# A graph layer on one core: TensorE gathers two of 13 tiles, SyncE eleven tiles row by row, and a tile's counts become one column

### Which function is being tuned?

```python
h = relu(layernorm(x))
hW = einsum('nd,tdf->tnf', h, W_edge) + b_edge[:, None, :]
msg = hW[etypes, src]
seg = dst * T + etypes
counts = segment_sum(ones(E), seg, N * T)
agg = segment_sum(msg / counts[seg][:, None], dst, N)
hN = einsum('nd,tdf->tnf', h, W_node) + b_node[:, None, :]
out = x + relu(hN[ntypes, arange(N)] + agg)
```

### What does the change do?

PE gathers tiles 0, 7, 13, 20, 26, ... (117 in all). SyncE gathers tiles 75, 140, ..., 725 (11), each as 128 DMAs of one row, whose addresses it loads sixteen at a time into registers; they go into two buffers of their own. POOL keeps 654. ACT issues the stores that SyncE issued, and loads the sources of each PE tile with a DMA of its own. A tile's count matmul takes the one-hot (padded to 128 columns) as the weights and one column of ones; a group's columns are copied out by ACT, turned by one matmul and copied again. Cut to its core:

```diff
-PE_EVERY = 7
-PE_TILES = 112
+PE_EVERY = 13
+PE_OF = 2
+PE_TILES = 120
+SP_GROUP = 16
+SP_FIRST = 75
+SP_EVERY = 65
+    PE_AT = [(PE_EVERY * i + PE_OF - 1) // PE_OF for i in range(G_TILES + PICK_GROUP)]
+    SP_TILES = list(range(SP_FIRST, NT - 24, SP_EVERY))
...
             with sp.If(unordered < 1):
-                for b in range(NB):
-                    n = NROW if b == LAST else P
-                    sp.wait_ge(s_final, b + 1)
-                    sp.dma_start(out[b * P:b * P + n], outb[0:n, b % 2]).then_inc(s_stored[b % 2], 16)
...
+                for i, t in enumerate(SP_TILES):
+                    if i >= 2:
+                        sp.wait_ge(s_tile, SP_TILES[i - 2] + 1)
+                    for e in range(0, P, SP_GROUP):
+                        half = e // SP_GROUP % 2 * SP_GROUP
+                        sp.reg_load(src_reg[half:half + SP_GROUP], sp_src[i:i + 1, e:e + SP_GROUP])
+                        for q in range(SP_GROUP):
+                            row = sp.snap(src_reg[half + q], min_val=0, max_val=N - 1)
+                            sp.dma_start(rows_sp[e + q:e + q + 1, i % 2], table[ds(row, 1), :]).then_inc(s_sprow[i % 2], 16)
...
             def load_sources(g):
...
+                for q in range(PICK_GROUP):
+                    lo = PE_AT[g * PICK_GROUP + q] * P
+                    assert lo + P <= E
+                    view = bass.AP(src.tensor, src.offset + lo, [[0, P], [1, P]])
+                    act.dma_start(src_b[:, g % 2, q * P:(q + 1) * P], view).then_inc(s_srcb[g % 2], 16)
...
+            def columns_out(c):
                 act.wait_ge(s_tile, end_of_group(c))
                 if c >= 1:
+                    act.wait_ge(s_colsT, c)
+                q = row_of_group(c) + first_of_group(c) - (COUNT_OFF + STEP * c)
+                n = end_of_group(c) - first_of_group(c)
+                nc.scalar.activation(cols[:, q:q + n], p_count[:, q:q + n], ACT.Copy).then_inc(s_cols, 1)
...
+            def store(b):
+                n = NROW if b == LAST else P
+                act.wait_ge(s_final, b + 1)
+                act.dma_start(out[b * P:b * P + n], outb[0:n, b % 2]).then_inc(s_stored[b % 2], 16)
...
-                nc.tensor.matmul(p_count[:, 0:WIN], lhsT=one_col[:, P - 1 - u:2 * P - 1 - u], rhs=onehot[:, t % ONEHOTS],
-                                 start=t == first_of_group(c), stop=t == end_of_group(c) - 1).then_inc(s_tile, 1)
+                nc.tensor.matmul(p_count[:, u:u + 1], lhsT=onehot[:, t % ONEHOTS], rhs=ones[:, 0:1],
+                                 start=True, stop=True).then_inc(s_tile, 1)
+
+            def columns_turned(c):
...
+                nc.tensor.matmul(to[:, 2 * P:2 * P + WIN], lhsT=cols[:], rhs=ident_b[:, 0:WIN], start=True, stop=True).then_inc(s_colsT, 1)
...
-                if u == 40:
+                if u == COUNT_OFF + STEP + 1:
+                    columns_turned(b)
+                if u == COUNT_OFF + STEP + 3:
                     counts(b)
```

More of the change, by code:

```diff
@@ L57, in gnn_program @@
     STEP = P // PACE
-    G_TILES = min(PE_TILES, ((NT - 16) // PE_EVERY) // PICK_GROUP * PICK_GROUP)
+    G_TILES = min(PE_TILES, ((NT - 16) * PE_OF // PE_EVERY) // PICK_GROUP * PICK_GROUP)
     G_GROUPS = G_TILES // PICK_GROUP
-    PERIOD = PICK_GROUP * PE_EVERY
     BW = SPAN * T
@@ L69, in gnn_program @@
     table = nc.dram_tensor("h_table", (N, 3 * D), BF16, kind="Internal").ap()
+    PE_AT = [(PE_EVERY * i + PE_OF - 1) // PE_OF for i in range(G_TILES + PICK_GROUP)]
     def by_pe(t):
-        return t % PE_EVERY == 0 and t // PE_EVERY < G_TILES
+        return t in PE_AT[:G_TILES]
+    SP_TILES = list(range(SP_FIRST, NT - 24, SP_EVERY))
+    assert not [t for t in SP_TILES if by_pe(t)]
     def pool_tiles_before(t):
-        return t - min(-(-t // PE_EVERY), G_TILES)
-    POOL_TILES = [t for t in range(NT) if not by_pe(t)]
+        return t - len([s for s in PE_AT[:G_TILES] if s < t]) - len([s for s in SP_TILES if s < t])
+    POOL_TILES = [t for t in range(NT) if not by_pe(t) and t not in SP_TILES]
     def last_tile_of_bank(k):
@@ L140, in gnn_program @@
         rows_pe = sb("rows_pe", [P, ROWS_PE, 3, D], BF16)
-        onehot = sb("onehot", [P, ONEHOTS, WIN], BF16)
+        rows_sp = sb("rows_sp", [P, 2, 3 * D], BF16)
+        sp_src = sb("sp_src", [len(SP_TILES), P], I32)
+        onehot = sb("onehot", [P, ONEHOTS, P], BF16)
         src_b = sb("src_b", [P, 2, PICK_GROUP * P], I32)
@@ L178, in gnn_program @@
         ones = sb("ones", [P, P], BF16)
-        one_col = sb("one_col", [P, 2 * P - 1], BF16)
+        ident_b = sb("ident_b", [P, P], BF16)
+        cols = sb("cols", [P, P], BF16)
         one_f = sb("one_f", [P, 1], F32)
@@ L300, in gnn_program @@
         s_rows = sem("s_rows")
+        s_cols = sem("s_cols")
+        s_colsT = sem("s_colsT")
+        s_spsrc = sem("s_spsrc")
+        s_sprow = [sem(f"s_sprow{k}") for k in range(2)]
         s_ct = sem("s_ct")
@@ L386, in _ @@
                                      dst[E - P:E - P + 1].rearrange("(r e) -> r e", e=1)).then_inc(s_first, 16)
+            sp.dma_start(sp_src[:], bass.AP(src.tensor, src.offset + SP_FIRST * P, [[SP_EVERY * P, len(SP_TILES)], [1, P]])).then_inc(s_spsrc, 16)
             sp.wait_ge(s_flag, 1)
@@ L389, in _ @@
             with sp.If(unordered < 1):
-                for b in range(NB):
-                    n = NROW if b == LAST else P
-                    sp.wait_ge(s_final, b + 1)
-                    sp.dma_start(out[b * P:b * P + n], outb[0:n, b % 2]).then_inc(s_stored[b % 2], 16)
-                for k in range(2):
-                    sp.wait_ge(s_stored[k], 16 * ((NB + 1 - k) // 2))
+                src_reg = [sp.alloc_register(f"src{u}") for u in range(2 * SP_GROUP)]
+                sp.wait_ge(s_table, 16 * N_TAB)
+                sp.wait_ge(s_spsrc, 16)
+                for i, t in enumerate(SP_TILES):
[7 more added lines that the diff above has]
+                            sp.dma_start(rows_sp[e + q:e + q + 1, i % 2], table[ds(row, 1), :]).then_inc(s_sprow[i % 2], 16)
             with sp.Else():
+                sp.wait_ge(s_spsrc, 16)
                 def store(b, row, n):
@@ L422, in _ @@
                            allow_small_or_imprecise_dtypes=True).then_inc(s_const, 1)
-            nc.gpsimd.memset(one_col[:], 0.0)
+            nc.gpsimd.memset(ident_b[:], 1.0)
+            nc.gpsimd.memset(onehot[:, :, WIN:P], 0.0)
             nc.gpsimd.iota(iota_w[:], [[1, WIN]], base=0, channel_multiplier=0,
@@ L430, in _ @@
             pool.wait_ge(s_const, N_CONST - 3)
-            nc.gpsimd.memset(one_col[:, P - 1:P], 1.0).then_inc(s_const, 1)
+            nc.gpsimd.affine_select(out=ident_b[:], in_=ident_b[:], compare_op=ALU.is_equal, fill=0.0, base=0,
+                                    pattern=[[-1, P]], channel_multiplier=1).then_inc(s_const, 1)
             nc.gpsimd.memset(ones[:], 1.0).then_inc(s_const, 1)
@@ L495, in load_sources @@
             def load_sources(g):
[L496 to L500, removed]
+                for q in range(PICK_GROUP):
[3 more added lines that the diff above has]
+                    act.dma_start(src_b[:, g % 2, q * P:(q + 1) * P], view).then_inc(s_srcb[g % 2], 16)
             def sources_to_half(g):
-                act.wait_ge(s_srcb[g % 2], 16 * (g // 2 + 1))
+                act.wait_ge(s_srcb[g % 2], 16 * PICK_GROUP * (g // 2 + 1))
                 if g >= 2:
@@ L590, in rows_out, with counts_out @@
                 if i >= ROWS_PE:
-                    act.wait_ge(s_tile, PE_EVERY * (i - ROWS_PE) + 1)
+                    act.wait_ge(s_tile, PE_AT[i - ROWS_PE] + 1)
                 nc.scalar.activation(rows_pe[:, i % ROWS_PE], p_rows.rearrange("p (k d) -> p k d", k=3), ACT.Copy).then_inc(s_rows, 1)
-            def counts_out(c):
+            def columns_out(c):
                 act.wait_ge(s_tile, end_of_group(c))
                 if c >= 1:
+                    act.wait_ge(s_colsT, c)
+                q = row_of_group(c) + first_of_group(c) - (COUNT_OFF + STEP * c)
+                n = end_of_group(c) - first_of_group(c)
+                nc.scalar.activation(cols[:, q:q + n], p_count[:, q:q + n], ACT.Copy).then_inc(s_cols, 1)
+            def counts_out(c):
+                act.wait_ge(s_colsT, c + 1)
+                if c:
                     act.wait_ge(s_cnt, c)
-                q = row_of_group(c)
-                nc.scalar.activation(counts_T[q:q + STEP], p_count[q:q + STEP, 0:WIN], ACT.Copy).then_inc(s_ct, 1)
+                frm = p_count if c == LAST else p_odd
+                nc.scalar.activation(counts_T[:], frm[:, 2 * P:2 * P + WIN], ACT.Copy).then_inc(s_ct, 1)
             def base_out(b):
@@ L611, in _ @@
                         if end_of_group(c) == s:
[L612 to L615, removed]
+                            columns_out(c)
+                            if c == LAST:
+                                counts_out(c)
+                    b, r = divmod(s - (COUNT_OFF + STEP + 2), STEP)
```

(80 more changed lines are left out.)

### What did one profiled run look like?

The page is one execution under the profiler, slowest core; times in us unless marked ns, Lnnn a source line. Parts: engine busy times, 40 slices in busy tenths (PEclk is TensorE's granted clock), DMA queues, the critical chain, the costliest instruction groups (busy, mean ns, idle before and its releaser), DMA issues.

```text
span 903.3 us, 22612 instructions
## 1 busy us (share of the span) xinstructions
PE 820.0 (91%) x7337; PEld 624.4 (69%) x7337; DVE 681.3 (75%) x2760; ACT 234.1 (26%) x485; POOL 654.6 (72%) x698
## 2 busy tenths in 40 slices
PE   0599999999999999899999999999999999999886
PEld 0356777777777677677777777677776777777665
DVE  6786878778778778688688687787787787786445
ACT  3412232222222222222222222222222222222210
POOL 2577777777777777777777777777777777777771
PEclk9999999999999999999999999999999999999959
DMA  8433333333333333333333333333333333332331
GB/s 266 140 90 87 88 90 91 88 93 91 91 90 93 91 88 90 89 92 92 88 92 91 89 92 88 92 92 89 92 91 88 92 90 89 92 89 80 83 83 32
DMA packets 62131, 84.86 MB, mean 94 GB/s; under 512 B 13217, under 2 KB 50594, under 8 KB 61890
## 3 DMA queue, kind: packets, MB, share of 16 engines
q0 software_dynamic: 32352, 66.30, 27.7%
q1 hardware_dynamic: 15266, 9.99, 3.8%
q10 hardware_dynamic: 14400, 7.08, 2.9%
HBM read 79.32 MB, written 4.00 MB: 92 GB/s over the span
## 4 chain that ended last, share of the span: by engine, by line
PE 76%; DVE 9%; issue 5%; POOL 5%; ACT 3%; DMA 2%; DVEq 0%; POOLq 0%; SPq 0%; ACTq 0%
PE p_gather L1057 43%; PE acc L1041 14%; POOL rows L458 5%; PE p_even L1114 5%; PE p_odd L1114 4%; PE p_even L1070 4%; PE p_count L1048 3%; DVE picks L772 3%; DVE onehot L763 1%; DMA rows<-h_table,src_T 1%; ACT rows_pe L592 1%; ACT sums L577 1%; DVE part L852 1%; DMA x_sb<-in_x 1%; PE p_even L1092 1%
## 5 line engine op out<-in xcount | busy, mean ns | idle before, releaser
L458 POOL DMA_INDIRECT rows<-h_table,src_T x674 | 642.4, 953 | 211.8 <-issue 196.5
L1057 PE MATMUL p_gather<-h,picks 128*128 128x384 bf16 x2700 | 551.4, 328 | 0.0
L772 DVE TENSOR_SCALAR picks<-src_h,pick_id 128x384 bf16<-128x384 f16 x900 | 349.9, 404 | 12.9 <-PE p_gather L1057 12.6
L1057 PEld LDWEIGHTS p_gather<-h,picks 128*128 128x128 bf16 x2700 | 245.0, 102 | 93.6 <-DVE picks L772 2.2
L1041 PE MATMUL acc<-onehot,rows 128*128 128x112 bf16 x2022 | 233.3, 231 | 10.6 <-DMA rows<-h_table,src_T 8.0
L763 DVE TENSOR_SCALAR onehot<-iota_w,rel_T 128x112 bf16<-128x112 bf16 x782 | 206.3, 267 | 1.1 <-DVE rel_T L754 0.7
L1048 PE MATMUL p_count<-onehot,one_col 128*128 128x112 bf16 x782 | 168.2, 215 | 1.4 <-ACT counts_T L599 1.4
L1041 PEld LDWEIGHTS acc<-onehot,rows 128*128 128x128 bf16 x2022 | 137.4, 101 | 42.4 <-issue 23.9
L592 ACT ACTIVATE rows_pe<-p_gather 128x384 bf16<-128x384 f32 x108 | 52.9, 490 | 331.3 <-PE p_gather L1057 331.3
L783 DVE TENSOR_TENSOR sums<-sums,acc 128x112 f32<-128x112 f32 x124 | 33.5, 270 | 137.5 <-ACT sums L577 124.0
L577 ACT ACTIVATE sums<-acc 128x400 f32<-128x400 f32 (+3 forms) x125 | 62.3, 498 | 205.9 <-PE p_count L1048 205.9
(11 more groups left out here) (126 smaller groups left out, 314.3 us busy)
## 6 DMA issues: line engine op xcount, KB each, us to landing
rows<-h_table,src_T POOLq DMA_INDIRECT x674
src_b<-in_src ACTq DMA_DIRECT2D x36, 192.0 KB
nty_row<-in_node_type SPq DMA_DIRECT2D x1, 1562.5 KB
out<-outb SPq DMA_DIRECT2D x24, 64.0 KB
h_table<-h SPq DMA_DIRECT2D x2, 672.0 KB
x_sb<-in_x SPq DMA_DIRECT2D x2, 448.0 KB, 6.7
h_table<-h SPq DMA_DIRECT2D x1, 576.0 KB
w_n<-in_L_gnn_W_node SPq DMA_DIRECT2D x1, 512.0 KB
```

The source lines that it names most:

```text
L458: return nc.gpsimd.indirect_dma_start(rows[:, slot].rearrange("p k d -> p (k d)"), None, table, bass.IndirectOffsetOnAxis(ap=idx, axis=0))
L772: nc.vector.tensor_scalar(picks[:, g % 2, j].rearrange("p (q e) -> p q e", q=PICK_GROUP), src_h[:, g % 2, :, 0:P], pick_id[:, j:j + 1], No ...
L1057: last = nc.tensor.matmul(p_rows, lhsT=picks[:, g % 2, j, q * P:(q + 1) * P], rhs=h3[:, j].rearrange("p k d -> p (k d)"), start=j == 0, st ...
```

### What were the times without the change?

| of the profiled execution | |
|---|---|
| its own time, its span | 905.05 us, 903.3 us |
| PE, DVE, POOL, ACT busy | 820.0, 681.3, 654.6, 234.1 us |
| PE busy from 90 to 830 us | 707.8 of 740 us |
| PE's waits for rows gathered by POOL | 8.0 us in 16 waits |
| first and last start of a POOL gather | 38.9 us, 885.4 us |
| SyncE's issue of 26 loads of `first_i` (32 values each) | 12.27 us |

### Did it help?

Change in run time: +2.4%.

The changed kernel takes 926.39 us (925.81 to 928.07, four runs) against 905.29 us before: a ratio of 1.0235 (95% interval 1.0219 to 1.0252), 21 us slower. Its profiled execution has a span of 924.1 us. In what follows PE is TensorE, DVE is VectorE, ACT is ScalarE and POOL is GpSimd.

What follows compares the result with a forecast made beforehand. The prediction took POOL and PE together as the bound: PE about 14 us later, the tail 17 us shorter, sum -3 us, with a few microseconds into PE's gaps about -6 us: 900 us, range 882 to 924.

Steps and rivals of the forecast that it cites:

- POOL gets 25 us less to do: On POOL's gathers: 20 tiles taken away (9 to PE, 11 to SyncE) at 1.25 us each, 25 us less.
- TensorE gets 37 us more gather matmuls: On PE: nine more gathered tiles bring 225 more gather matmuls at 0.163 us each, +37 us.
- The one-column count gives 15 us back: On PE: a count of one column instead of 112 saves about 0.02 us on each of 782, about 15 us.
- The 8 us in which TensorE waits for POOL's rows can be returned: PE's own work grows 22 us, 8 us of waiting offsets it: the last gathered tile comes about 14 us later.
- a few microseconds more fall into its gaps: On PE: a few microseconds of added matmuls fall into its gaps, turning the sum of -3 us into about -6 us.
- With POOL ahead, the tail of 27 tiles takes 17 us less: Last 27 tiles: POOL some 20 slots ahead, so they go at DVE's 0.62 us a tile, 17 us less.
- SyncE just keeps up: On SyncE: 128 loads a tile at 0.47 us each, 60 us against about 73 us between its tiles.
- 14 - 17 - 3: Whole kernel: PE about 14 us later, tail 17 us shorter, a few microseconds into PE's gaps; about -6 us.
- the forecast's other side, 925 us: Count no cheaper, its next weight load exposed, tail gains little: PE's 37 us less 8 stand, 925 us; slower had 0.36.
- the balance of two engines: Whole kernel: POOL hardly ever waits, PE is about 95% busy mid-span and waits only 8.0 us for rows; both bound it.

### Why was the prediction wrong?

The main cause: the nine tiles moved from POOL to TensorE put 38 us of matmuls on the engine that set the pace over nearly all of the run, and the 20 tiles taken from POOL gave back less: the tail became 11.6 us shorter, and ahead of it TensorE had waited only 3.7 us for POOL's rows. With TensorE at one tile in seven again, and all the rest of the change kept, the kernel took 895.52 us, a ratio of 0.9871 to the kernel before; the change as a whole has 1.0235. With two of 13 kept and each gather matmul cut from 384 to 352 columns, which takes about as much off TensorE as the nine tiles brought (443.7 us of gather matmuls up to tile 754, against 442.3 before and 480.6 with the change), it took 894.09 us.

The forecast was 900 us, a gain of 6. Step by step:

- *POOL gets 25 us less to do.* As far as POOL goes this held: a gather with its gap still took 1.25 us. It was worth that much only where POOL ends last. At one tile in seven, eleven tiles fewer on POOL moved the time from 908.34 to 895.52 us; at two of 13, giving POOL the eleven back left it at 926.66 against 926.39 us.
- *TensorE gets 37 us more gather matmuls.* Held: between the first tile and tile 754 they took 442.3 us before and 480.6 us after.
- *The one-column count gives 15 us back.* The count went from 49 to 28 ns, 16 us over the tiles, as forecast. The Trainium skill ("TensorE: Matmul & The Clock Gate", Back-to-back issue gap) puts the isolated gap of a warm matmul of 1 to 64 columns at an issue floor of about 25 ns; the 28 ns of this trace, with a weight load for each, are close to that. On the time the shorter count was worth 8 to 11 us: with the 112-column counts put back alone the kernel took 937.39 us, a ratio of 1.0327 against 1.0235.
- *The 8 us in which TensorE waits for POOL's rows can be returned, so that it comes to the last gathered tiles 14 us later, and a few microseconds more fall into its gaps.* This step failed. TensorE came to tile 754, the last that it gathers, 33.5 us later. Only 3.7 of the 8.0 us lay ahead of that tile, the others in the tail that the forecast counted once more, and the gaps did not absorb the added work but grew: the waits for the rows that TensorE gathers itself went from 9.8 to 16.3 us, those for VectorE's parts of the products from 5.6 to 14.4 us. These waits go with the two of 13 and not with POOL: in all five kernels with two of 13 that were measured they are 13 to 16 and 13 to 15 us, with 654 or 665 tiles on POOL, and in the three with one of seven 10 to 11 and 6 to 7 us.
- *With POOL ahead, the tail of 27 tiles takes 17 us less.* Right in kind: POOL was ahead, and from tile 754 to the last it took 23.1 us instead of 34.8, 11.6 less. The forecast took 0.62 us a tile, VectorE's busy time alone; the tail went at 0.86 us, with VectorE busy 16.7 and TensorE 19.8 of its 23 us. The 11.6 us are more than the 4.3 us that TensorE had waited for rows in the old tail: from 854.7 to 878.5 us it had also run at the lower level of its clock, 0.50, and in the new tail it ran at 1.00. How much of the 11.6 us is the clock's was not measured.
- *SyncE just keeps up.* Held: 1408 rows in 727.8 us, of which it waited 21.1 us, are 0.50 us a row and 64 us a tile, and TensorE never waited for them.

So 14 - 17 - 3 should have read 33.5 - 11.6, with 1.1 us less behind the last tile: the 20.8 us between the two spans. The time given for the forecast's other side, 925 us, nearly came true, but by luck. Its ground was a count that is no cheaper, and the count was cheaper; and its working, 37 less 8 us on top of 906, makes 935 and not 925 us.

The reading that misled was the balance of two engines: POOL hardly ever waited, so it looked like the bound whose relief could pay for TensorE's added work. But TensorE waited for POOL only 8 us in all, 3.7 of them ahead of the tail, so that relieving POOL had little to give there. TensorE's busy share, 91% before and 90% after, did not show the difference. The Trainium skill ("Perfetto Trace Analysis", Identifying the Most-Contended Engine) says that the busy share of matmuls is not a good measure of how close TensorE is to its roofline; that the share fell by a point while TensorE came to tile 754 33.5 us later is in line with it.

Rivals that fell: SyncE's 1408 row loads (without them the time was the same), VectorE's 75 added selections (with 101 us less of selections the kernel still took 921.08 us), and ScalarE's stores and loads with the extra steps of the counts (with all of these kept and TensorE at one tile in seven the kernel was faster than before, 0.9871). What these steps cost by themselves is not shown: with them and the one-column counts as all that was left of the change, the ratio was 1.0004, but there POOL could hide a cost as it hid the saving. Not settled is why TensorE's waits for VectorE's parts are longer at two of 13; they stayed with the selections cut. The traces show what VectorE did just ahead of them. In the kernel before it had each time, 8 of 8, just waited for ScalarE's copy of a PSUM bank. After the change, seven of 18 come within 1.7 us of a wait of VectorE for a selection buffer that TensorE's gathers still held, and those waits grew from 12.6 to 32.2 us. That these are the cause was not tried.

### What carries over to other kernels?

When two engines run side by side with neither far ahead, read in the profile how long each waits for the other before moving work across. With the shorter counts and one tile in seven, where TensorE waited 14.4 us for rows, eleven tiles fewer on POOL gave 12.8 us; at two of 13, where it waited for none, they gave nothing. The waits are a guide and not a price: the tail gained 11.6 us where 4.3 us of waits stood in the profile. Here a tile costs POOL 1.25 us and TensorE 25 x 0.163 = 4.1 us, so a move of nine tiles against 16 us of savings was too much, while the savings together with eleven tiles moved to SyncE, which had little else to do, gave 1.3%. Here a saving on one of two balanced engines showed only together with one on the other: the shorter counts without a tile taken from POOL gave nothing, with SyncE's eleven tiles 12 us. SyncE's tiles without the shorter counts were not tried.

### What did the runs show of the hardware?

SyncE gathered rows from DRAM at 0.50 us each, with addresses from registers, beside POOL's indirect DMAs, and without a measurable effect on these: a gather of POOL took 953 ns with SyncE's loads and 952 ns in the kernel without them. The timeline of SyncE's queue in the changed kernel (start us, us, what it issued):

```profile
49.41 727.84 SPq L419 DMA_DIRECT2D rows_sp<-h_table  x1408
```

and what it waited for in that time, by its waits (total us, times, longest us):

```profile
SPq L416 <- PE p_count L1109: 21.1, 8, 8.9
```

The granted clock of TensorE fell in the tails paced by POOL. In the kernel before it stood at 0.50, the lower of the two levels of 1.2 and 2.4 GHz, from 854.7 to 878.5 us, and at 1.00, the upper, just before and behind that. TensorE had gathered its last tile at 849 us and was busy 3.4 of the 5.4 us ahead of the fall, and 20.2 of the 23.8 us at the lower level. As a mean the clock was 0.81 from 830 to 870 us, and 0.74 with TensorE at one tile in seven and SyncE's tiles kept:

```profile
830.00:870.00 40.00, 31.48 (x266) 25.19 (x264) 17.47 (x78) 7.08 (x18) 30.25 (x33) 0.74 0.31 81
```

In the changed kernel, whose gathering on TensorE goes on to 887 us and whose tail waits for no rows of POOL, it was 0.99 from 870 us to the end. The kernel with 0.74 was the faster one. The tail is not all of it: in the kernel with fewer selections the clock stood at the lower level for 3.4 us from 819.5 us, while TensorE was still gathering and had been busy 7.9 of the 9.5 us ahead of it.
